# A fused attention and mixture-of-experts layer: loops written out, two max rows in place of three, and the softmax division in the transposed layout

## What was changed

All loops of all engines are written out as straight code; work on blocks past the last (load, layer norm and transposes) is left out. `max_parts` makes two bf16 rows instead of three, in two operations instead of five. `attend` divides between two transposes, in place in `den`, and TensorE's later use of the bank waits for the first of its stages instead of the last.

```diff
-            with dve.Fori(0, 2 * B // PB) as i:
+            for i in range(NB // PB):
...
-                    q, times = later(i, p, 1, PB)
-                    normalize(n + 1, (p + 1) % 2, q, 16 + 128 * times)
+                    if n + 1 < NB:
+                        q, times = later(i, p, 1, PB)
+                        normalize(n + 1, (p + 1) % 2, q, 16 + 128 * times)
...
-            with pe.Fori(0, B) as b:
+            for b in range(B):
...
-                for r in range(PARTS):
+                for r in range(MROWS):
                     sp.dma_start(qs[g][KR + r:KR + r + 1, h, :, :]
...
-                dve.wait_ge(m_rows[h], 48 * (u + 1))
-                nc.vector.tensor_scalar(mparts[h][:, 0, :], bAV[0][0:16, 0:P], -1.0, None, ALU.mult)
-                nc.vector.tensor_scalar(nm[:, :], bAV[0][0:16, 0:P], -1.0, None, ALU.mult).then_inc(mn_ready, 1)
-                dve.wait_ge(mn_ready, M + 1)
-                nc.vector.tensor_tensor(nmr[:, :], nm[:, :], mparts[h][:, 0, :], ALU.subtract).then_inc(mp_step, 1)
-                dve.wait_ge(mp_step, 2 * M + 1)
-                nc.vector.tensor_copy(mparts[h][:, 1, :], nmr[:, :]).then_inc(mp_step, 1)
-                dve.wait_ge(mp_step, 2 * M + 2)
-                nc.vector.tensor_tensor(mparts[h][:, 2, :], nmr[:, :], mparts[h][:, 1, :], ALU.subtract
-                                        ).then_inc(mp_ready, 1)
+                dve.wait_ge(m_rows[h], 16 * MROWS * (u + 1))
+                top = bAV[0][0:16, 0:P]
+                nc.vector.tensor_scalar(mparts[h][:, 0, :], top, -1.0, None, ALU.mult).then_inc(mp_step, 1)
+                dve.wait_ge(mp_step, M + 1)
+                nc.vector.scalar_tensor_tensor(mparts[h][:, 1, :], top, -1.0, mparts[h][:, 0, :], ALU.mult, ALU.subtract
+                                               ).then_inc(mp_ready, 1)
...
                     nc.vector.transpose(den[:, :], bAV[c][:, :]).then_inc(den_ready, 1)
...
-                    nc.vector.transpose(rden[:, :].rearrange("p (n r) -> p n r", r=32),
-                                        rsum[:, :].rearrange("p (n a) -> p n a", a=1).to_broadcast([P, 16, 32])
-                                        ).then_inc(den_ready, 1)
+                    nc.vector.tensor_tensor(cells[:, :, 0:DH], cells[:, :, 0:DH],
+                                            rsum[:, :].rearrange("p (n a) -> p n a", a=1).to_broadcast([P, 16, DH]),
+                                            ALU.mult).then_inc(den_ready, 1)
...
-                    nc.vector.tensor_tensor(att[c][:, :], bAV[c][:, :], rden[:, :], ALU.mult
-                                            ).then_inc(att_done, 1)
+                    nc.vector.transpose(att[c][:, :], den[:, :]).then_inc(att_done, 1)
...
-                        pe.wait_ge(mn_ready, 2 * u + 2)
+                        pe.wait_ge(mp_ready, 1 + 2 * u + 2)
                     else:
-                        pe.wait_ge(att_done, 2 * u + 2)
+                        pe.wait_ge(den_ready, 6 * u + 1)
```

More of the change, by code:

```diff
@@ L34 @@
 PARTS = 3
+MROWS = 2
 TERMS_Q = (0, 0, 0, 1, 1, 2)
@@ L59, in layer_kernel @@
     PB = 4
+    NB = N // BLK
     assert (C, H, E, T, B) == (256, 1024, 8, 1024, 8) and N // BLK == 2 * B
@@ L95, in layer_kernel @@
         mxBr = sb("mxBr", [P, HG * 4])
-        nm = sb("nm", [16, P])
-        nmr = sb("nmr", [16, P])
-        mparts = [sb(f"mparts{i}", [16, PARTS, P], BF16) for i in range(2)]
+        mparts = [sb(f"mparts{i}", [16, MROWS, P], BF16) for i in range(2)]
         banks = [ctx.enter_context(nc.psum_tensor(f"bank{i}", [P, 512], F32)) for i in range(8)]
@@ L151, in layer_kernel @@
         den = sb("den", [P, 512], F32, p2)
-        rden = sb("rden", [P, 512], F32, p2)
         rsum = sb("rsum", [P, 16], F32, p2)
@@ L222, in layer_kernel @@
         mt_ready = sem("max_transposed")
-        mn_ready = sem("max_negated")
         mp_step = sem("max_parts_step")
@@ L467, in loads @@
                 sp.wait_ge(ln_done, n + 2)
-                load_x((n + 2) % (2 * B), p)
+                if n + 2 < NB:
+                    load_x(n + 2, p)
                 if p == 0:
@@ L485, in stores @@
                                  .rearrange("a r t -> r a t"), qst[k][:, :, :]).then_inc(q_stored[k], 16)
-            with sp.Fori(0, B - 1) as i:
+            for i in range(B - 1):
                 for p in range(2):
@@ L493, in _ @@
             stores(B - 1, 0)
-            loads(B - 1, 1)
             for k in range(4):
@@ L508, in _ @@
             for i in range(2):
-                sp.wait_ge(x_ready[i], 16 * (B + 1))
+                sp.wait_ge(x_ready[i], 16 * B)
             sp.wait_ge(s_outx, 16 * B)
@@ L540, in _ @@
             load_w2(0)
-            with sp.Fori(0, B) as b:
+            for b in range(B):
                 for g in range(NG):
@@ L576, in _ @@
             sp.wait_ge(w2_ld, 16 * (B + 1))
-            sp.wait_ge(m_rows[0], 48 * (U + 2))
+            sp.wait_ge(m_rows[0], 16 * MROWS * (U + 2))
             for c in range(2):
@@ L647, in settled @@
                 pool.sem_inc(pool_passed, 1)
-            with pool.Fori(0, 2 * B // PB) as i:
+            for i in range(NB // PB):
                 for p in range(PB):
                     n = PB * i + p
-                    inverse_deviation(n + 2)
+                    if n + 2 < NB:
+                        inverse_deviation(n + 2)
                     for k in range(4):
@@ L734, in _ @@
             pool.sem_inc(att_split, 4)
-            with pool.Fori(0, B) as b:
+            for b in range(B):
                 for g in range(NG):
@@ L806, in _ @@
             act.wait_ge(c_rest, 1)
-            with act.Fori(0, 2 * B // PB) as i:
+            for i in range(NB // PB):
                 for p in range(PB):
@@ L813, in _ @@
                                              bias=biasT[:, RB + m:RB + m + 1]).then_inc(g_act, 1)
-                    for c in range(KC):
-                        high(c, n + 1, (p + 1) % 2)
+                    if n + 1 < NB:
+                        for c in range(KC):
+                            high(c, n + 1, (p + 1) % 2)
                     act.wait_ge(v_stored, 16 + 64 * n)
@@ L913, in _ @@
             act.wait_ge(att_zero, 1)
-            with act.Fori(0, B) as b:
+            for b in range(B):
                 for g in range(NG):
@@ L949, in _ @@
         def _(dve):
-            chain = {"base": 0, "n": 0}
+            chain = {"n": 0}
             def link(ins):
@@ L955, in link @@
                 ins.then_inc(dstep, 1)
-                dve.wait_ge(dstep, chain["base"] + chain["n"])
+                dve.wait_ge(dstep, chain["n"])
             dve.sem_inc(g_dve, 2 * GD)
@@ L1008, in _ @@
             o.then_inc(c_rest, 1)
-            start = chain["n"]
             def bc(ap):
                 return ap.rearrange("p (t a) -> p t a", a=1).to_broadcast([P, TB, E])
-            with dve.Fori(0, 2 * B // PB) as i:
-                S_ = small
-                chain["base"] = start + i * CHAIN1
-                chain["n"] = 0
+            S_ = small
+            for i in range(NB // PB):
                 for p in range(PB):
@@ L1028, in _ @@
                     hidden(3)
-                    q, times = later(i, p, 1, PB)
-                    normalize(n + 1, (p + 1) % 2, q, 16 + 128 * times)
+                    if n + 1 < NB:
+                        q, times = later(i, p, 1, PB)
+                        normalize(n + 1, (p + 1) % 2, q, 16 + 128 * times)
                     hidden(5)
                     hidden(7)
[L1033 to L1036, removed]
+                    if n + 1 < NB:
+                        for c in range(KC):
+                            low(c, n + 1, (p + 1) % 2)
+                    if n + 2 < NB:
+                        buf, times = later(i, p, 2, 2)
+                        statistics(n + 2, buf, times + 1)
                     dve.wait_ge(l_ready, n + 1)
@@ L1098, in _ @@
                                           ).then_inc(slot_ready, 1)
-                assert chain["n"] == CHAIN1, chain["n"]
             dve.drain().then_inc(phase, 1)
@@ L1105, in _ @@
             dve.sem_inc(att_done, 2)
+            dve.sem_inc(den_ready, 3)
             dve.sem_inc(mp_ready, 1)
             for h in range(2):
-                dve.sem_inc(m_rows[h], 48)
+                dve.sem_inc(m_rows[h], 16 * MROWS)
             for c in range(2):
@@ L1147, in attend @@
             def attend(u, g, c, stage):
-                D = 3 * (2 * u + c)
+                D = 3 * (2 * u + c) + 3
+                cells = den[:, :].rearrange("p (n r) -> p n r", r=32)
                 if stage == 0:
@@ L1157, in attend @@
                     dve.wait_ge(den_ready, D + 1)
-                    nc.vector.reciprocal(rsum[:, :], den[:, :].rearrange("p (n r) -> p n r", r=32)[:, :, DH]
-                                         ).then_inc(den_ready, 1)
+                    nc.vector.reciprocal(rsum[:, :], cells[:, :, DH]).then_inc(den_ready, 1)
```

(27 more changed lines are left out.)

## What the kernel has to compute

```python
def _layernorm(x):                        # eps 1e-5, over the last axis
    return (x - mean(x)) / sqrt(var(x) + eps)

def attn(x, w_qkv, w_o):                  # x 8 x 1024 x 256, 16 heads of 16
    q, k, v = split(x @ w_qkv)            # per head
    scores = q @ k.T / sqrt(256)          # causal
    p = softmax(scores, axis=-1)
    return (p @ v) @ w_o

def ffn(x, rw1, rb1, rw2, rb2, ew1, eb1, ew2, eb2):
    logits = relu(x @ rw1 + rb1) @ rw2 + rb2        # router, 8 experts
    vals, ids = top_k(logits, 2)
    probs = softmax(vals)
    # each token goes to its 2 experts, at most 1024 rows an expert
    h = relu(disp @ ew1 + eb1)                      # 256 -> 1024
    eo = h @ ew2 + eb2                              # 1024 -> 256
    return sum of the two experts' rows times probs

xn = _layernorm(x)
out = x + attn(xn, w_qkv, w_o) + ffn(xn, ...)
```

## Baseline

| | before |
|---|---|
| median time | 1965.79 us |
| the profiled execution: time, span | 1967.17 us, 1965.6 us |
| TensorE matmuls busy | 1807.6 us (92%) |
| VectorE busy | 1498.4 us (76%) |
| ScalarE busy | 1128.7 us (57%) |
| GpSimd busy | 839.4 us (43%) |
| instructions executed | 47438 |
| DMA that loads instructions | 1.82 MB + 1.23 MB |
| 780 to 830 us: TensorE, VectorE, ScalarE busy | 49.62, 43.38, 33.72 us |
| a pass of the second loop, from its first VectorE operation to the next (mean of 7) | 176.9 us |
| TensorE waiting for VectorE's hidden tiles (L1024) in the first loop | 11.4 us in 3 waits, the longest 4.1 us |
| the five operations of `max_parts` in order, mean of one | 273, 269, 304, 215, 390 ns |
| the four operations of `attend` in order, mean of one | 712, 247, 707, 690 ns |

### Profiler output for the unedited kernel

The page is one execution under the profiler, slowest core; times in us unless marked ns, Lnnn a source line. Parts: engine busy times, 40 slices in busy tenths (PEclk is TensorE's granted clock), DMA queues, the critical chain, the costliest instruction groups (busy, mean ns, idle before and its releaser), DMA issues. The chain is left out here.

```text
span 1965.6 us, 47438 instructions
## 1 busy us (share of the span) xinstructions
PE 1807.6 (92%) x12174; PEld 1145.7 (58%) x12174; DVE 1498.4 (76%) x4416; ACT 1128.7 (57%) x2373; POOL 839.4 (43%) x836
## 2 busy tenths in 40 slices
PE   5988989897799999999998999899899989989995
PEld 4766767675355556655655555566555556645653
DVE  4766666577788868878886888788688878878883
ACT  2333333233276756667776666677676756657772
POOL 4544545444543343334435344444443444334433
PEclk9999989898699989999999999999899999999997
DMA  9553544346546345343554544454546345444653
GB/s 302 172 172 118 161 139 139 117 148 169 112 69 116 62 91 92 71 82 68 112 90 86 94 72 86 70 104 77 93 67 114 58 86 96 80 87 68 109 90 54
DMA packets 165845, 205.95 MB, mean 105 GB/s; under 512 B 29307, under 2 KB 139523, under 8 KB 165456
## 3 DMA queue, kind: packets, MB, share of 16 engines
q1 hardware_dynamic: 140272, 180.00, 40.2%
q0 software_dynamic: 25312, 22.90, 7.5%
HBM read 119.89 MB, written 94.96 MB: 109 GB/s over the span
## 5 line engine op out<-in xcount | busy, mean ns | idle before, releaser
L860 ACT ACTIVATE pt<-bank 128x512 f32<-128x512 f32 (+3 forms) x1536 | 747.6, 493 | 441.8 <-PE bank L1358 410.0
L1121 DVE CUSTOM_DVE_ANT_0 bank<-bank,causal 128x128 f32<-128x128 f32 (+3 forms) x1056 | 517.7, 497 | 194.5 <-PE bank L1347 166.9
L1347 PE MATMUL bank<-ks,qs 96*128 96x512 bf16 (+3 forms) x1584 | 531.8, 336 | 36.6 <-DVE mxA L1121 14.3
L1358 PE MATMUL bank<-qs,ks 99*128 99x512 bf16 (+3 forms) x1536 | 524.9, 342 | 36.3 <-issue 23.5
L1124 DVE TENSOR_REDUCE mxB<-bank 128x1 f32<-128x512 f32 x528 | 349.5, 685 | 38.3 <-PE bank L1347 33.8
L1358 PEld LDWEIGHTS bank<-qs,ks 99*128 99x128 bf16 x1536 | 149.9, 98 | 334.1 <-ACT pt L860 240.1
L687 POOL TENSOR_SCALAR_AFFINE_SELECT pt<-pt 128x512 f32<-128x512 f32 x256 | 166.8, 651 | 386.8 <-ACT pt L860 386.4
L1379 PE MATMUL bank<-pt,vh 128*32 128x512 f32 (+3 forms) x3072 | 327.3, 498 | 0.1
L1347 PEld LDWEIGHTS bank<-ks,qs 96*128 96x128 bf16 x1584 | 157.2, 99 | 101.4 <-DVE mxB L1121 34.8
L710 POOL TENSOR_TENSOR hl<-hf,hh 128x512 fp32r<-128x512 f32 x128 | 162.7, 1277 | 35.0 <-ACT hh L901 35.0
L1249 PE MATMUL bank<-w2l,hh 128*128 128x256 f32 x512 | 173.4, 339 | 0.0
(11 more groups left out here) (162 smaller groups left out, 3396.6 us busy)
## 6 DMA issues: line engine op xcount, KB each, us to landing
ks<-qk_parts SPq DMA_DIRECT2D x204, 128.0 KB, 4.1
qs<-qk_parts SPq DMA_DIRECT2D x204, 128.0 KB, 6.4
qk_parts<-qst SPq DMA_DIRECT2D x64, 384.0 KB, 2.6
wstage<-in_L_ffn_ew_dram SPq DMA_DIRECT2D x18, 1024.0 KB, 6.2
vh<-v_ones SPq DMA_DIRECT2D x33, 512.0 KB, 3.5
v_ones<-vst SPq DMA_DIRECT2D x64, 256.0 KB, 3.0
xb<-in_L_attn_x_dram SPq DMA_DIRECT2D x18, 512.0 KB, 4.1
out_dram<-wob POOLq DMA_DIRECT2D x36, 256.0 KB, 4.6
```

The costliest lines, as they stand in the source:

```text
L860: nc.scalar.activation(pt[s % 2][:, j, 0:nq], bS2[j % 2][:, 0:nq], ACT.Exp, scale=RS).then_inc(exp_done, 1)
L1121: nc.vector.tensor_tensor_reduce(bank, bank, causal[:, 512 - nk:512], 1.0, LOWEST, ALU.add, ALU.max, accum_out=dst).then_inc(s1_max, 1)
L1347: o = mm(bank[:, 0:nk], qs[g][0:KR, qt // 4, j, P * (qt % 4):P * (qt % 4 + 1)], ks[g][0:KR, kc, j, 0:nk], start=True, stop=True)
L1358: o = mm(bank[:, 0:nq], ks[g][0:KR + PARTS, kt // 4, j, P * (kt % 4):P * (kt % 4 + 1)], qs[g][0:KR + PARTS, c, j, q0 - 512 * c:512], start ...
```

## A guess before measuring

The second loop was taken as mostly TensorE-bound where undisturbed, with pauses at loop turns. Savings of 45.5 + 21 + 4 + 10 = 80.5 us from 1965.8 gave 1885 us, range 1865 to 1910 us.

## Measured

Run time went down by 4.2%.

With the change the kernel took 1884.74 us (median of 4 runs, 1882.92 to 1885.35), before 1967.05 us in the runs beside them (4 runs, 1965.77 to 1968.47). The ratio is 0.958, 95% interval 0.9563 to 0.9596: 82 us faster.

The account below looks back on a forecast made before the run.

Parts of the forecast that it names:

- Seven turns of the second loop at 6.5 us, 45.5 us: End of second-loop passes: TensorE and VectorE pauses plus a lower clock cost 6.5 us at each of 7 inner turns.
- About 2 us of each turn for the lower clock: Behind a second-loop turn: clock granted at 0.50, the 1.2 GHz level, for some 8 us, costing about 2 us more.
- Three turns of the first loop at 7 us, 21 us: First-loop turns: VectorE held 6.73 us, TensorE waits up to 4.1 us and runs slowly; 7 us for each of 3.
- Straight code fetches no more: Instruction loading: the 3.05 MB of transfers are already 64 bytes for each of the 47,438 executed instructions.
- 4 us for the surplus seventeenth block: End of the first loop: skipping the seventeenth block gives about 4 us.
- 10 us from VectorE's shorter chains: Max rows and attend on VectorE: 2.2 us per head group, 70 us over 32; a seventh, 10 us, should show.
- the division as 0.6 of the 2.2 us saved a group: In attend: a 707 ns transpose swapped for a half-size product, counted as 2 x 0.3 us per head group.
- The rival, a product held at about 1 us: In attend: new SBUF product held at 1031 ns, half the excess exposed, and pauses stay: 1990 us; slower given 0.03.
- Its other half, that the pauses stay in straight code: At loop turns, part of the 1990 us rival: the pauses belong to fetching and stay; slower given 0.03.

## Looking back

### Why the prediction was right

The forecast was 1885 us, measured were 1884.74 us. The main cause is the one forecast: at the end of each pass the taken branch of a loop stops an engine for microseconds, and ten such turns lay on the path. Straight code with the old arithmetic brought 60.9 us (1958.2 to 1897.3 us) and the new arithmetic with the loops kept 12.9 us (1958.2 to 1945.2 us), and 66.0 of the 82.0 us in the two traces lie across the turns. The sum of the two is 74 of 82 us; the kernel before had run at 1967 us beside the change, and at 1958 us beside these two. Not every step held, and some misses cancelled.

- *Seven turns of the second loop at 6.5 us, 45.5 us.* Across these turns the traces differ by 46.9 us; 44.6 us with straight code alone, 6.4 us a turn. The size held. The stops of the two engines lie beside each other and don't add up: with the loop on TensorE alone the turns cost 6.2 us each, with the loop on VectorE alone 3.3 us each, and with loops on all engines, in the kernel with the new arithmetic, 5.9 us (41.6 us in 7). With its loop alone TensorE carries the whole price, by a stop of 4.21 us and a clock that then had a mean of 0.61 for 4 us. The forecast had read one turn of the kernel before, at which TensorE stood 2.64 us and VectorE's second pause held the third score tile. Four of the seven turns have such a short stop of TensorE (2.6 to 2.7 us) with a second pause of 2.3 to 3.2 us on VectorE behind it; at the other three TensorE stood 4.2 to 4.4 us and VectorE waited for it. Both kinds of turn took about the same there (51.7 to 52.8 us and 52.2 to 53.0 us), so the size came out although one turn doesn't show which engine is the late one.
- *About 2 us of each turn for the lower clock.* The clock stood at 0.50 behind the turn before and at 1.00 after the change. Where only TensorE looped, the loss worked out from the windows was 1.6 us, near the 2 us; in the kernel before the low clock lasted longer (0.50 over 8 us, 0.78 over the next 4) and lay in part under the wait for VectorE, and its share of the price there wasn't measured.
- *Three turns of the first loop at 7 us, 21 us.* 19.1 us. There it is VectorE's pause: with a loop on VectorE alone two taken turns cost 5.8 and 6.6 us, behind a pause of 6.39 us.
- *Straight code fetches no more.* It held, and more: 36080 instructions and 2.30 MB against 47438 and 3.05 MB, 64 bytes for each instruction both times. The forecast missed that a quarter of the executed instructions (11352, none of them left in straight code) were register arithmetic of the loops. They cost little: inside the passes straight code saved 3.5 us of 994.6 with the old arithmetic and 0.9 us with the new. With the loop on TensorE alone 2.83 MB were loaded for 39817 instructions, 71 bytes for each, so a looping body fetched somewhat more than it executed.
- *4 us for the surplus seventeenth block.* This step failed. From the third turn to the last mark of the first loop the saving is 1.2 us, and 0.8 us over the inside of all four passes. The work lay where VectorE had time: in the last block it was busy for 19.2 of 27.2 us before and for 14.9 of 26.4 us after.
- *10 us from VectorE's shorter chains.* It came out a little larger: 12.9 us by the medians with the loops kept, 12.5 us in straight code (1897.27 to 1884.74 us), of which 10.4 us lie inside the passes of the second loop and 2.3 us across its turns. The split was wrong in kind. The forecast counted the division as 0.6 of the 2.2 us saved a group, but with the two rows and the old division the kernel took 1885.70 us against 1884.74. The two rows carry all of it. They take 0.27 + 0.28 us where the five operations took 1.45, between two row maxima for which TensorE waits, and with them TensorE's waits before those tiles fell from 34.8 to 24.4 us. The gain was a seventh of VectorE's saved work by a guess and not by a wait that had been read, so the nearness of the 10 us is in part luck.
- *The rival, a product held at about 1 us.* The product with both operands in SBUF took 422 ns on average over its 64 cases, near the 415 ns of the row it was taken from. The rival's own sum was too large as well: held as long beyond its work as the product of 1031 ns is beyond the small ones of 192 ns, 839 ns, the product would take 1.26 us, 0.55 us more than the 707 ns of the transpose and not 0.8, so about 1983 us instead of 1990. Its other half, that the pauses stay in straight code, failed too: they went.

The two overestimates (1.9 and about 3 us) and the two underestimates (1.4 and 3.9 us) nearly cancel, which is why the time is nearer than its terms. That cancelling is luck. The 3.9 us also hold the 3.5 us that straight code gave inside the passes, for which the forecast had no term.

The Trainium skill, "Runtime: NRT & Kernel Launch", section "Instruction fetch mechanics", says of branches: "Branching breaks sequential prefetch", and that a target outside the two pages held must be fetched by DMA before the engine can go on. The traces agree. At each taken branch that stopped TensorE or VectorE an instruction transfer starts after the branch and lands before the engine goes on: with TensorE alone looping 16 KB transfers start 1.5 to 2.2 us after the branch, which ends 1.7 to 2.1 us after the last has landed; with VectorE alone looping the next operation starts 1.4 to 1.7 us after an 8 KB transfer has landed. TensorE's taken branches of the first loop are followed by no transfer of its own in the next 8 us, and they took 0.2 us; a pass there has about 1200 of its instructions, against 3000 in the second loop. The branches that fall through stop nothing. This is the order of events at these turns, not an experiment: no run changed the fetch by itself.

### What to carry to other kernels

Price a loop by its turns, engine by engine: put the last operation of a pass and the first of the next side by side, add what the clock loses behind the stop, and take the largest engine's price, not the sum. Read more than one turn, since the stop of one and the same branch came in two lengths. An idle time of a few microseconds whose releaser is only "issue", once a pass, is this cost, and here it went away with straight code, which fetched no more than the loops had. On VectorE look for chains of small operations that stand between two results for which TensorE waits; shortening those paid here, while a shorter division spread over slots with room did not.

### What was unexpected of the hardware

- The same kind of instruction shows its stop in two ways. TensorE's taken branch in the second loop is recorded as 4.3 to 6.0 us long; VectorE's is at most 74 ns and the 2.6 to 6.7 us come behind it.
- The stop isn't one constant: behind VectorE's branch it was 6.73 and 6.39 us in the first loop but 2.78 and 2.64 us in the second, and TensorE's branch at the end of the first loop's passes was recorded as 0.2 us, with no stop. For VectorE the difference is when the instruction transfer starts: 4.5 us after the branch in the first loop and 1.0 to 1.3 us after it in the second, where VectorE alone looped. What delays it stays open; no run varied the distance of the jump or the load on the DMA engines.
- TensorE's stop has two lengths. With one 16 KB instruction transfer behind the branch TensorE stood 2.5 to 2.7 us, with two side by side 4.1 to 4.4 us. In the kernel before four turns were of the short kind and three of the long (23.5 us in 7), with the new arithmetic and all engines looping two and five, and with TensorE looping alone all seven were long (29.5 us in 7). What decides between one and two stays open.
- All straight with three rows, 37.9 us lay between the last mark of the first loop and the first of the second, against 34.7 us with two rows and 35.3 us in the kernel before. That trace is of the slowest of the kernel's four runs (1900.72 us, median 1897.27), so it may be of that one run; the cause wasn't found.
